# Four-layer gated decoder on 8 cores: fewer blocks and fewer stage ends

## The chip, the cores and the metric

One Trainium2 chip, all 8 of its cores. Every core runs the same program on its own 2 of the 16 sequences (layer 0 is computed for all 16 sequences on every core). Nothing is exchanged between the cores. The metric is the device time of the slowest core in microseconds.

## The reference, cut to what matters

Four layers, each a gated cross attention and a gated feed-forward part on `x` (16 x 56 x 128) with a context of 16 x 1500 x 128. Layer norm without gain runs ahead of each part, and what a part gives is added to `x` with a tanh gate:

```
for layer in 0..3:
    x = x + tanh(g_xattn[layer]) * attention_layer(layernorm(x), ctx)
    x = x + tanh(g_ffn[layer])   * feed_forward_layer(layernorm(x))
layernorm(x) = (x - mean) / sqrt(var + 1e-5)
```

Layer 0: attention over a few context rows, an 8-bit fake-quantised feed-forward part. Layers 1 and 2: 16-head attention over 1500 keys with a bias, then 10 experts (layer 1: 2 shared, 8 routed) and a slot memory with a GRU step (layer 2). Layer 3: attention with two sets of keys and inner norms, then 8 routed linear experts. Attention in layers 1 and 2 ends with a projection by `Wo`, the slot part with one by `wo`.

## The kernel before

All instructions are written out by hand, per engine, with semaphores. A stage is a function; `program` calls eight of them in order, each through `run_stage`: `layer0_attention`, `layer0_ffn`, `cross_attention` (layer 1), `layer1_ffn`, `cross_attention` (layer 2), `layer2_ffn`, `layer3_attention`, `layer3_ffn`; then `store_out`. Within a stage there are one to four blocks (`with nc.Block()`): a block holds one instruction stream for each engine, and the order inside a stream is the order written. At a block's end every engine drains and all five meet in a barrier before any goes on to the next block. At a stage's end `run_stage` also clears the stage's semaphores (one instruction on the GpSimd queue, line 279) and holds a second barrier of all engines (line 280).

Tokens of a core: 112 rows of `k.x_all[:, 0, :]` by 128 columns, one tile, so every norm and every projection of layers 1 to 3 is a short chain of small instructions from engine to engine. Three helpers matter here:

- `layer_norm` (line 416) has a block of its own: VectorE statistics (L357, L360), ScalarE square root (L382) and then `warm`, a one-column activation (L412) that makes ScalarE load the next function's table early, VectorE reciprocal and scaling (L364, L367), TensorE transpose (L399), VectorE copy to `k.xnT` (L375). TensorE runs filler matmuls meanwhile (`keep_clock`, L333). It stands ahead of `layer1_ffn`, `layer3_attention` and `layer3_ffn`. In the other stages the norm is already inside the main block.
- `project_and_add` (line 456) has a block of its own as well: TensorE matmul with the output weights (L471) and 4 fillers, ScalarE `warm` to the square root's table, VectorE bias (L484, where there is one) and gated add (L489). It stands behind both calls of `cross_attention` and behind `layer2_ffn`. In `layer2_ffn` its block also carries the last third of the DMAs that lay out layer 3's first keys (`C.lay_keys`, on the SyncE queue).
- In `layer1_ffn` the norm's block issues the loads of 4 experts; the main block issues 2 more, then the tiles of layer 2's bias (`side_rows<-in_fside`, `upcoming.sync_tokens_side`), and VectorE clamps each bias tile (`guard_bias`, L1293 and L1294) between its own steps.

The semaphores of the layer 1 context (`attention_context`, 23) and of layer 0's weights (`layer0_weights`, 6) are allocated ahead of the first stage and never cleared. By the allocations in the code the stages have 23, 13, 33, 9, 33, 27, 25 and 11 semaphores of their own, in order.

## Time and profile before

| | |
|---|---|
| median of 3 runs | 526.53 us (525.71 to 527.96) |
| the profiled execution's own time | 526.55 us |
| its span, slowest core (core 6) | 524.6 us |
| spans of the 8 cores | 520.0 to 524.6 us |
| busy share, TensorE / VectorE / ScalarE / GpSimd | 84% / 75% / 54% / 36% |
| DMA, mean over the span | 85 GB/s |

The profile is of the slowest core. Times of instructions are from the start of the span; some 2 us lie outside it (launch and end). TensorE's share contains the fillers. A busy share is an average over stages with different limits, so the stage ends are read one by one in the rows below: an engine's queue entries (names with a q behind them, such as POOLq) are the drains, semaphore events and clears, and the other rows are work.

### The profile page before, as it was taken

The page shows a single profiled execution, that of the slowest core. Times are in us where ns is not written, and L with a number is a line of the kernel's source. Part 1 is how long each engine was busy: PE and PEld are TensorE (multiplying, and loading weights), DVE is VectorE, ACT ScalarE, POOL GpSimd, SP SyncE. Part 2 cuts the span into 40 slices and gives each one's busy share as a digit, 9 for nine tenths or more (in the row PEclk, how much of TensorE's full clock was granted, in tenths as well). Part 3 has the DMA queues.
Part 4 walks back from the last instruction along what each step waited for, and adds up shares of the span by engine and source line. Part 5 has one row for each costly group of instructions (what it writes and reads, how often), then busy time and mean ns, then how long its engine had stood idle before and what let it go on. Part 6 is the DMA issues. An engine that isn't in the chain of part 4 may idle for free. (4 is left out here: it accounts for less than half of the span.)

```text
span 524.6 us, 10590 instructions; the slowest of 8 cores (520.0 to 524.6 us)
## 1 busy us (share of the span) xinstructions
PE 442.5 (84%) x4047; PEld 273.8 (52%) x4047; DVE 393.9 (75%) x891; ACT 280.7 (54%) x492; POOL 187.0 (36%) x210
## 2 busy tenths in 40 slices
PE   8899999997677788877857999997788778888865
PEld 3456766763233665754743677763445335454422
DVE  2675577977756887896776888745658999999954
ACT  3535334533625876873314779755437675546611
POOL 5317223721001632430001001005508899868810
PEclk9888888888877998898978799999889999999996
DMA  8701720084010054310999109500627260600000
GB/s 231 189 1 36 171 61 2 1 191 159 0 60 2 2 134 103 108 47 2 271 221 212 39 1 175 170 1 1 146 78 176 60 177 1 169 10 2 3 0 4
DMA packets 14397, 44.84 MB, mean 85 GB/s; under 512 B 2554, under 2 KB 2794, under 8 KB 14236
## 3 DMA queue, kind: packets, MB, share of 16 engines
q1 hardware_dynamic: 14348, 44.18, 33.8%
q8 instruction: 32, 0.52, 0.4%
q14 instruction: 17, 0.14, 0.1%
HBM read 25.10 MB, written 0.06 MB: 48 GB/s over the span
## 5 line engine op out<-in xcount | busy, mean ns | idle before, releaser
L333 PE MATMUL ps<-pick_rows 128*128 128x512 bf16 x175 | 54.0, 438 | 8.8 <-PEq L280 7.0
L2841 ACT ACTIVATE probs<-ps 125x896 f32<-125x896 f32 x48 | 43.9, 914 | 31.9 <-PE ps L2795 31.7
L2916 POOL TENSOR_TENSOR folded<-probs 125x448 f32<-125x448 f32 x48 | 54.6, 1137 | 7.4 <-ACT probs L2841 6.2
L2863 DVE TENSOR_REDUCE top<-ps 125x16 f32<-125x896 f32 x48 | 51.9, 1081 | 3.4 <-PE ps L2779 3.3
L2018 POOL TENSOR_SCALAR l2a_mask_T<-l2a_mask_T 125x672 f32<-125x672 int32 x2 | 3.8, 1893 | 88.4 <-DMA l2a_mask_T<-in_mask_T 44.3
L333 PEld LDWEIGHTS ps<-pick_rows 128*128 128x128 bf16 x175 | 18.3, 111 | 31.7 <-issue 22.5
L2795 PE MATMUL ps<-own_head,minus_top_T 128*128 128x448 bf16 x96 | 26.5, 357 | 7.5 <-ACT minus_top_T L2833 7.5
L1827 ACT ACTIVATE l1a_probs_T<-ps 125x448 f32<-125x448 f32 x48 | 23.1, 543 | 13.3 <-PE ps L1722 13.3
L412 ACT ACT_TABLE_LOAD x18 | 23.1, 1283 | 13.0 <-PEq L1664 10.4
L2875 DVE TENSOR_REDUCE sums<-folded 125x16 f32<-125x448 f32 x48 | 29.1, 607 | 0.3 <-POOL folded L2916 0.3
L2779 PEld LDWEIGHTS ps<-q_blocks,k_rows 128*128 128x128 bf16 x384 | 23.5, 98 | 10.1 <-issue 1.7
L2809 PE MATMUL ps<-probs,v_scaled 125*32 125x224 f32 x384 | 27.7, 362 | 1.1 <-POOL v_scaled L2926 1.1
L1900 DVE CUSTOM_DVE_ANT_0 parts_region<-ps,side_rows,l2a_row_floor 112x1000 f32<-112x1000 f32 x16 | 20.1, 1258 | 11.2 <-PE ps L1707 11.0
L1812 ACT ACTIVATE parts_region<-parts_region,xn_T 112x1500 f32<-112x1500 f32 x16 | 24.8, 1549 | 5.7 <-DVE xn_T L1906 5.6
L2779 PE MATMUL ps<-q_blocks,k_rows 128*128 128x112 bf16 x384 | 26.7, 213 | 0.7 <-PEq L2698 0.7
L1432 POOL TENSOR_SCALAR tok_tmp<-scratch 128x500 f32<-128x500 f32 x6 | 3.6, 604 | 66.4 <-ACT scratch L1326 66.4
L1827 ACT ACTIVATE l2a_probs_T<-ps 125x448 f32<-125x448 f32 x48 | 22.9, 542 | 6.3 <-PE ps L1722 6.3
L1722 PEld LDWEIGHTS ps<-const_pack,parts_region 112*125 112x125 f32 x192 | 24.6, 197 | 2.4 <-issue 0.9
L1722 PE MATMUL ps<-const_pack,parts_region 112*125 112x112 f32 x192 | 24.8, 281 | 0.0
L606 PE MATMUL ps<-side_rows 128*32 128x320 f32 x256 | 21.9, 485 | 1.3 <-DVE k_rows L800 0.9
L1705 PE MATMUL ps<-k_rows,l2a_q_blocks 96*112 96x500 bf16 x48 | 19.6, 408 | 3.8 <-DVE xn_T L1900 3.2
L2926 POOL TENSOR_TENSOR v_scaled<-v,rinv 125x128 f32<-125x128 f32 x48 | 19.5, 410 | 5.1 <-DVE rinv L2881 2.7
(415 smaller groups left out, 1118.9 us busy)
## 6 DMA issues: line engine op xcount, KB each, us to landing
k_rows<-parts_region SPq DMA_DIRECT2D x48, 187.5 KB, 11.4
k_rows<-k_parts SPq DMA_DIRECT2D x48, 187.5 KB, 3.7
side_rows<-in_fside SPq DMA_DIRECT2D x5, 656.2 KB, 22.6
parts_region<-in_ctxT SPq DMA_DIRECT2D x4, 750.0 KB, 5.8
experts<-in_experts SPq DMA_DIRECT2D x6, 384.0 KB, 6.4
side_rows<-in_fside SPq DMA_DIRECT2D x1, 1968.8 KB, 10.1
k_rows<-in_pack_l1a SPq DMA_DIRECT2D x2, 752.0 KB, 14.6
side_rows<-in_ctxT SPq DMA_DIRECT2D x2, 750.0 KB, 6.4
```

What stands on the lines that cost most here:

```text
L333: pe.matmul(k.ps[:, bank, 0:512], table[:, 0:128], table[:, 0:512], start=True, stop=True)
L412: act.activation(k.warmed[:, k.warms:k.warms + 1], k.c["eps"] if src is None else src, func)
L1722: ins = pe.transpose(ps[0:CH, T_BANK + g, j * TP:(j + 1) * TP], lg_at(t)[:, c * CH:(c + 1) * CH], k.ident[0:TP, 0:TP])
L1812: act.activation(lg_at(t), lg_at(t), ACT.Exp, bias=neg[:, u, t:t + 1], accum_out=sums[:, u, t:t + 1]).then_inc(p_ready, 1)
L1827: act.activation(pT[:, t // 2 % 2, g * GT:(g + n) * GT, t % 2 * TP:(t % 2 + 1) * TP].rearrange("p (g j) n -> p g j n", g=n), ps[0:CH, T_BA ...
L2779: ins = pe.matmul(pair_of(m)[:, a, at * TP:(at + 1) * TP], C.kx[:, n % SETS3, t, c * CH:c * CH + 128], qx[:, b, t, :], start=(at == 0), st ...
L2795: ins = pe.matmul(heads(pair_of(m)[:, a, :]), minus_T[:, m % SLOTS_S].rearrange("p a n -> p (a n)"), own_head[:, a * HEADS // 2:(a + 1) * ...
L2809: ins = pe.matmul(ps[32 * g:32 * g + 32, O_BANK, 0:GQ], vs[:, m % RING, 32 * g:32 * g + 32], pr[:, m % RING, g * GQ:(g + 1) * GQ], start=( ...
L2841: act.activation(pr[:, m % RING, :].rearrange("p (a n) -> p a n", a=2), pair_of(m)[0:CH], ACT.Exp).then_inc(exped, 1)
L2863: v.tensor_reduce(top[:, m % FOLD_RING, :].rearrange("p (a h) -> p a h", a=2), pair_of(m)[0:CH].rearrange("p a (h q) -> p a h q", q=S), X, ...
L2875: v.tensor_reduce(sums[:, m % RING, :], folded[:, m % FOLD_RING, :].rearrange("p (h q) -> p h q", h=HEADS), X, ALU.add).then_inc(sum_done, 1)
L2916: pool.tensor_tensor(folded[:, m % FOLD_RING, :].rearrange("p (h q) -> p h q", h=HEADS), z[:, :, 0:S // 2], z[:, :, S // 2:S], ALU.add).th ...
```

## The change

- `run_stages` takes several stages and ends them all with one clear and one barrier. It is called four times: layer 0's two stages; layer 1's attention (this call also clears the semaphores of the layer 1 context and of layer 0's weights, by `since`); layer 1's feed-forward part with layer 2's attention; layer 2's feed-forward part with both stages of layer 3. So of eight clears and barriers four are left; those behind `layer0_attention`, `layer1_ffn`, `layer2_ffn` and `layer3_attention` go.
- The three projections move to the end of the streams of the block ahead of them, with their `warm` at the end of ScalarE's stream. TensorE's projection now waits on semaphores for its inputs.
- The three norms with blocks of their own move to the head of the streams of the block behind them; TensorE then waits for `k.xnT` by semaphore.
- The DMA issues of those blocks move with them: in `layer1_ffn` all 6 experts are issued in one go, in `layer2_ffn` all three thirds of `C.lay_keys`.

The number of matmuls, vector steps, activations and DMAs does not change. The diff, cut to its core:

```diff
             with ExitStack() as scope1:
+                before_layer1 = k.nc.snapshot_sems()
                 P1 = attention_context(k, rows_scope, 1)
...
-                run_stage(k, lambda k, scope: layer0_attention(k, scope, P1, W0, P2))
-                run_stage(k, lambda k, scope: layer0_ffn(k, scope, W0, P1))
+                run_stages(k, lambda k, scope: layer0_attention(k, scope, P1, W0, P2),
+                           lambda k, scope: layer0_ffn(k, scope, W0, P1))
...
-                run_stage(k, lambda k, scope: cross_attention(k, scope, P1, P2))
+                run_stages(k, lambda k, scope: cross_attention(k, scope, P1, P2), since=before_layer1)
             P2.take_tokens_side(rows_scope)
-            run_stage(k, lambda k, scope: layer1_ffn(k, scope, P2))
             C = layer3_context(k)
-            run_stage(k, lambda k, scope: cross_attention(k, scope, P2, after=C))
+            run_stages(k, lambda k, scope: layer1_ffn(k, scope, P2),
+                       lambda k, scope: cross_attention(k, scope, P2, after=C))
...
-            run_stage(k, lambda k, scope: layer2_ffn(k, scope, C))
-            run_stage(k, lambda k, scope: layer3_attention(k, scope, C))
-            run_stage(k, lambda k, scope: layer3_ffn(k, scope, C))
+            run_stages(k, lambda k, scope: layer2_ffn(k, scope, C),
+                       lambda k, scope: layer3_attention(k, scope, C),
+                       lambda k, scope: layer3_ffn(k, scope, C))
...
-def run_stage(k, stage):
-
-    before = k.nc.snapshot_sems()
-    with ExitStack() as scope:
-        stage(k, scope)
+def run_stages(k, *stages, since=None):
+
+    before = since or k.nc.snapshot_sems()
+    for stage in stages:
+        with ExitStack() as scope:
+            stage(k, scope)
     k.nc.clear_and_free_semaphores(k.nc.allocated_since(before))
     k.nc.all_engine_barrier()
...
+def layer_norm_vector(v, k):
+
+    norm_vector_head(v, k, TILES)
+    norm_vector_turned(v, k, TILES, 0)
+
+
+def layer_norm_scalar(act, k):
+
+    norm_scalar_root(act, k, TILES)
+    warm(act, k, ACT.Exp)
+
+
+def layer_norm_tensor(pe, k):
+
+    keep_clock(pe, k, FILL_BANK, 4)
+    norm_tensor(pe, k, TILES, 0)
+    keep_clock(pe, k, FILL_BANK, 1)
+    pe.wait_ge(k.ln["moved"], k.ln_moves + 1)
...
+def project_tensor(pe, k, w, ready):
+
+    for sem, value in ready:
+        pe.wait_ge(sem, value)
+    pe.matmul(k.ps[0:TP, 0, 0:D], k.attT[:, 0:TP], w, start=True, stop=True).then_inc(k.proj["done"], 1)
+    keep_clock(pe, k, FILL_BANK, 4)
+
+
+def project_vector(v, k, gate, bias=None):
+
+    v.wait_ge(k.proj["done"], k.proj_calls + 1)
+    y, x, tmp = k.ps[0:TP, 0, 0:D], k.x_all[:, 0, :], k.tmp_a[:, 0, :]
+    if bias is not None:
+        v.tensor_tensor(tmp, y, bias[0:TP, :], ALU.add).then_inc(k.proj["biased"], 1)
...
+    v.scalar_tensor_tensor(out=x, in0=y, scalar=k.gate[:, gate:gate + 1], in1=x, op0=ALU.mult,
+                           op1=ALU.add).then_inc(k.proj["added"], 1)
...
@@ cross_attention, ends of the streams
             keep_clock(pe, k, FILL_BANK, 2)
+            project_tensor(pe, k, w["Wo"], [(s_free, 2 * HT * B), (att_moved, B)])
...
                 masked_share(B - 1)
+            warm(act, k, ACT.Sqrt)
...
             scale(B - 1)
+            project_vector(v, k, layer, w["bo"] if biased else None)
...
-    project_and_add(k, w["Wo"], layer, w["bo"] if biased else None)
@@ layer1_ffn
-    layer_norm(k, loads=loads)
...
-            load_late(sp, EXPERTS_NEXT, EXPERTS1 - ready)
+            load_late(sp, 0, EXPERTS1 - ready)
             upcoming.sync_tokens_side(sp)
...
+            layer_norm_tensor(pe, k)
             pe.wait_ge(pack_in, 16)
...
+            layer_norm_vector(v, k)
             upcoming.guard_bias(v, 1, 1)
@@ layer2_ffn
             C.values(pe, 0, 0)
+            project_tensor(pe, k, w["wo"], [(s["read_moved"], 1)])
...
             C.move_values(v, 0, 0)
+            project_vector(v, k, 6, w["bo"])
...
-            for part in range(PARTS - 1):
+            for part in range(PARTS):
                 C.lay_keys(sp, 0, part)
     norm_counted(k, TILES)
-    project_and_add(k, w["wo"], 6, w["bo"], sync=lambda sp: C.lay_keys(sp, 0, PARTS - 1))
```

In `layer3_attention` and `layer3_ffn` the call of `layer_norm` goes in the same way, and the load of `C.ffn_pack` moves into the next block's SyncE stream.

## Rows read from the trace of the kernel before

**Rows 1.** Span and mean granted clock of two of the eight cores
```profile
core 2: 520.0 us, clock 0.912
core 6: 524.6 us, clock 0.898
```

**Rows 2.** The eight clears at stage ends: duration in ns (min/median/max), first and last start
```profile
L279 POOLq EVENT_SEMAPHORE_RANGE_CLEAR  x8: 88/167/218, 128.2 to 521.9; - x8
```

**Rows 3.** The clears behind layer 1's attention and feed-forward part, same columns
```profile
L279 POOLq EVENT_SEMAPHORE_RANGE_CLEAR  x1: 218/218/218, 247.2 to 247.2; - x1
...
L279 POOLq EVENT_SEMAPHORE_RANGE_CLEAR  x1: 88/88/88, 275.2 to 275.2; - x1
```

**Rows 4.** Block end and stage end, layer0_attention (first two) and layer3_attention
```profile
L567 DVEq EVENT_SEMAPHORE  x1: 21/21/21, 128.1 to 128.1; - x1
...
L280 DVEq EVENT_SEMAPHORE  x1: 21/21/21, 128.6 to 128.6; - x1
...
L2944 DVEq EVENT_SEMAPHORE  x1: 21/21/21, 510.6 to 510.6; - x1
...
511.30 0.29 DVE L357 BATCH_NORM_STATS2 ln_bn_stats<-x_tok 112x6 f32<-112x128 f32 x1 [1.10 <-PEq L280]
```

**Rows 5.** Timeline, layer 1 attention into feed-forward: start, length, engine, line, [idle before]
```profile
244.82 0.21 DVE L1960 TENSOR_TENSOR att_T<-att_T,ps 128x56 f32<-128x56 f32 x1
...
245.33 1.28 ACT L412 ACT_TABLE_LOAD   x1 [4.81 <-PEq L1664]
...
245.36 0.44 PE L471 MATMUL ps<-l1a_out_weights,att_T 128*112 128x128 f32 x2 [0.30 <-PEq L1664]
...
245.64 1.03 PE L333 MATMUL ps<-pick_rows 128*128 128x512 bf16 x4
245.85 0.35 DVE L489 SCALAR_TENSOR_TENSOR x_tok<-ps,gate,x_tok 112x128 f32<-112x128 f32 x1 [0.82 <-PE ps L471]
246.62 0.20 ACT L412 ACTIVATE warmed<-const_pack 128x1 f32<-128x1 f32 x1
...
249.55 0.28 DVE L375 COPY xn_T<-ps 128x112 f32<-128x112 f32 x1 [0.41 <-PE ps L399]
...
250.37 0.33 PE L2117 MATMUL ps<-l1f_pack,xn_T 128*112 128x8 f32 x2 [0.65 <-PEq L419]
```

**Rows 6.** layer1_ffn: its windows row (busy us, clock, DMA share, GB/s), then timeline
```profile
246.00:275.00 29.00, 20.52 (x140) 16.01 (x137) 20.28 (x54) 8.91 (x20) 0.00 (x0) 0.91 0.90 220
...
262.45 0.55 DVE L1293 TENSOR_SCALAR tok_tmp<-side_rows 112x750 f32<-112x750 f32 x1 [1.90 <-DMA side_rows<-in_fside]
```

**Rows 7.** Timeline, end of layer 2's attention
```profile
356.65 0.22 DVE L1965 TENSOR_TENSOR att_T<-att_T,l2a_masked_values 128x56 f32<-128x56 f32 x1
...
357.15 1.28 ACT L412 ACT_TABLE_LOAD   x1 [5.58 <-PEq L1664]
...
358.45 0.20 ACT L412 ACTIVATE warmed<-const_pack 128x1 f32<-128x1 f32 x1
```

**Rows 8.** Timeline, layer2_ffn into layer3_attention
```profile
378.06 0.26 ACT L2312 ACTIVATE att_T<-ps 128x112 f32<-128x112 f32 x1 [2.77 <-PE ps L2276]
378.95 0.69 DVE L2640 TENSOR_TENSOR v<-ps,side_rows 125x512 f32<-125x512 f32 x1 [1.45 <-PE ps L2597]
...
380.44 0.29 DVE L484 TENSOR_TENSOR tok_tmp<-ps,side_rows 112x128 f32<-112x128 f32 x1 [0.80 <-PE ps L471]
380.77 0.35 DVE L489 SCALAR_TENSOR_TENSOR x_tok<-tok_tmp,gate,x_tok 112x128 f32<-112x128 f32 x1
...
382.37 0.30 DVE L357 BATCH_NORM_STATS2 ln_bn_stats<-x_tok 112x6 f32<-112x128 f32 x1 [1.25 <-PEq L280]
...
384.08 0.63 PE L333 MATMUL ps<-pick_rows 128*128 128x512 bf16 x1
...
385.02 0.74 PE L2702 MATMUL ps<-xn_T,side_rows 128*128 128x112 f32 x2 [0.30 <-PEq L419]
```

**Rows 9.** Timeline, the first work of layer3_ffn's main block
```profile
513.94 0.51 PE L2420 MATMUL ps<-side_rows,xn_T 128*112 128x8 f32 x2 [0.30 <-PEq L419]
```

More of the change, by code:

```diff
@@ L453, in own_banks @@
     return banks(ps, first, TILES)
[L456 to L490 removed]
+def project_tensor(pe, k, w, ready):
[8 more added lines that the diff above has]
+        v.tensor_tensor(tmp, y, bias[0:TP, :], ALU.add).then_inc(k.proj["biased"], 1)
+        k.proj_biased += 1
+        v.wait_ge(k.proj["biased"], k.proj_biased)
+        y = tmp
+    v.scalar_tensor_tensor(out=x, in0=y, scalar=k.gate[:, gate:gate + 1], in1=x, op0=ALU.mult,
+                           op1=ALU.add).then_inc(k.proj["added"], 1)
+    k.proj_calls += 1
 def layer0_attention(k, scope, P, W0, P2):
```

70 lines of the change are left out of this document (14 added, 56 removed).

## The prediction

> **What bounds the kernel now.** I read the spans and clocks of the cores first [rows 1]: the time is that of core 6, the core with the lowest granted clock, and the others lie up to 4.6 us below it. The page's busy shares name no single bound (they stand in the table above), so I went on to what the change touches: the queue entries at the stage ends [rows 2 to 4], and the timeline across each place where a block ends [rows 5, 7, 8, 9]. The reader is to see there that all five engines stop, and that what runs between two stops is a chain of short steps from engine to engine. Such a stop is never hidden: nothing else is in flight when the last engine arrives. The only thing that goes on meanwhile is DMA, so I read last where compute waits for a DMA after such a place. There is one in the stretch, in layer1_ffn [rows 6].
>
> **Price of a stage end.** Behind layer0_attention the block's own barrier lets the engines go at 128.1 and the stage end's at 128.6 [rows 4]: 0.5 us. Behind layer3_attention the block lets go at 510.6 and work starts at 511.30; less some 0.1 us from release to work, as the first work here starts 0.06 to 0.1 us behind a release, that is 0.6 us. Part of this is the clear. It takes 218 ns for the 33 semaphores of a cross attention and 88 ns for the 9 of layer1_ffn [rows 3], so 40 ns and 5.4 ns a semaphore. Without its clear a stage end costs 0.34 us by the first place (23 semaphores, 0.16) and 0.43 by the other (25, 0.17); I take 0.38. The four that go give 0.54 (23 semaphores), 0.47 (9), 0.56 (27) and 0.55 (25), together 2.12 us.
>
> The clears that stay grow, since the semaphores of the joined stages are cleared later: +23 x 5.4 ns = 0.12 behind layer0_ffn, +9 = 0.05 behind layer 2's attention, +52 = 0.28 at the end. Behind layer 1's attention come 29 that were never cleared, +0.16. No row has a clear of more than 33 [rows 2]; from below this growth is nothing (one instruction whatever the count, against which speak the two lengths), from above the straight line, 0.61 in all, and should a set fall apart into two ranges some 0.1 more each. I take the line.
>
> **Projection behind layer 1's attention** [rows 5]. `att_T` is ready at 245.03; the block barrier lets TensorE start L471 at 245.36. With a semaphore wait it starts at about 245.09 (a step of one engine follows another's within 0.05 to 0.1 us). What ends the projection's block is not the sum, though: ScalarE loads a table for 1.28 us and ends at 246.82, TensorE's fillers end at 246.67, the add at 246.20. Moved into the block ahead, ScalarE's load lies in the 4.81 us in which it was idle. Then TensorE is last: 245.09 + 1.31 (L471 to the end of the fillers) = 246.40. Gain 0.42, less the longer clear 0.16: 0.26.
>
> **Norm ahead of layer1_ffn.** `xn_T` is copied by 249.83 and TensorE goes on at 250.37, so 0.47 us are to be had by waiting on the semaphore instead (249.90). They are not kept. SyncE starts the expert loads and behind them the bias tiles at the stage's start, the DMA engines are 90% busy over the stage, and at 262.45 VectorE has waited 1.90 us for a bias tile [rows 6]. That tile comes when the bytes ahead of it are through; the stage starts 0.26 earlier in its own terms and so does the tile, and VectorE only waits 0.47 longer. That SyncE issues the last two experts without a stop changes little while the queue ahead is full. So 0; the upper bound is 0.47, the lower nothing, as no step is added.
>
> **Projection behind layer 2's attention** [rows 7]. Same form: ready at 356.87, TensorE from 356.93, fillers to 358.24 in place of ScalarE's end at 358.65. Gain 0.41, less 0.05 for the clear: 0.36.
>
> **layer2_ffn into layer3_attention** [rows 8]. This is the largest. `att_T` is ready at 378.32, but TensorE is in the value matmuls until about 378.9 and VectorE in L2640 until 379.64; both stay ahead of the projection in their streams. L471 then starts at 378.97 and its result is there at 379.45, behind L2640; so bias and add run from 379.68 for 0.68 us (L484's start to L489's end in the rows) to 380.36. ScalarE's table load from 378.36 ends with its activation at 379.85, the fillers at about 380.3. With 0.28 us from VectorE's end to the next block's first work (356.87 to 357.15 in [rows 7]) the norm starts at 380.64 in place of 382.37: 1.73, in which the stage end's 0.56 is contained. In the norm TensorE's filler ends at 384.71 and L2702 starts at 385.02; without the barrier 384.77, so 0.25. Together 1.98. SyncE's last two key DMAs, which stood behind the barrier, now go out some 4 us earlier; nobody waits for them in the trace, and what is issued ahead of them is done.
>
> At this place the rows and a rule part ways. The table load takes 1.28 us and the activation behind it starts at once (245.33 and 246.62 [rows 5]). The Trainium skill, in ScalarE: Activation LUTs, "What ACT_TABLE_LOAD costs", adds a drain of some 1.38 us to the load, 2.66 us for a switch; by that, ScalarE would end at 381.2 and be last, and the gain here would be 0.85 smaller. The trace does not agree, and the sum goes by the rows.
>
> **Norm ahead of layer3_ffn** [rows 9]. As before L2702, TensorE has 0.30 us of idle ahead of L2420, of which 0.24 goes. With the stage end's 0.55: 0.79.
>
> **Sum.** 0.54 - 0.12 (layer 0) + 0.26 (into layer1_ffn) + 0.47 (behind it) + 0.36 (behind layer 2's attention) + 1.98 + 0.79 (layer 3) - 0.28 (the end) = 4.00 us. The profiled execution took 526.55 us, 0.02 from the median 526.53; so 522.5 us. With the terms at their other ends (no growth of the clears and the 0.47 kept: +1.08; stage ends at 0.43 without their clears: +0.2) the gain is 5.3; with stage ends at 0.34 (-0.16), two ranges in each of the four clears that stay (-0.4) and 0.5 less at layer2_ffn, should the last third of the key DMAs or a fetch at the branch hold its block's end, it is 2.9. That is 521.2 to 523.6 from the costs alone. The runs of before lie 2.2 us apart.
>
> **Rivals.**
> 1. The time comes back behind the stops. The DMAs start at a stage's start and shift with it, so a wait for them gives back only what compute gained since, as in layer1_ffn. If a bias tile also held layer 2's attention, the 0.47 behind layer1_ffn would be lost there; if something other than the norm's chain held the start of layer 3's attention (its keys, or GpSimd's tables), all but some 0.3 of the 1.98. For it: the DMA engines at 90% in layer1_ffn [rows 6]. Against: no other DMA wait stands in the trace there. Both lost: 4.0 - 0.5 - 1.7 = 1.8, so 524.7.
> 2. The granted clock moves, the rival on the other side. Core 2 has clock 0.912 and 520.0 us, core 6 0.898 and 524.6 [rows 1]: 3.3 us for each 0.01. The stops are also rests for TensorE, and every later stage meets the clock's changes at other moments. A fall of 0.012 on the slowest core eats the 4.0 us; from 0.020 on the kernel is slower by over 0.5%: a fall of 0.022 gives 522.5 + 7.3 = 529.8. Against: fewer gaps speak rather for a higher clock, and 0.022 is more than the distance between the two cores. A rise is as possible, and gives 520 or less.
> 3. The switch of tables costs what the skill's rule says, as a delay in ScalarE that the rows don't show; the mechanism here is that ScalarE becomes the last engine of layer2_ffn's block. Worked out from rows: its load would have to end 0.5 us later than they show before anything moves, and a second load's length (1.28) on top gives 0.8 less: 523.3.
> 4. More than forecast: the tile in layer1_ffn lands early and the clears do not grow: 521.4 or less.
>
> **Numbers.** My forecast (gain 2.9 to 5.3) 0.60; rival 1, 0.18; rival 2, 0.10, of which 0.04 beyond the point where it is slower; rival 3, 0.04; rival 4 or a better clock, 0.08. A change under 0.5% (2.6 us) is not told from none here. Faster: 0.60 + 0.04 + 0.08 and little of the others: 0.73; same 0.23; slower 0.04. The range takes in rival 1 on the one side and a small clock gain on the other: 520.2 to 524.8.
>
> **What would show it.** In the changed profile: 4 entries of line 279's clear in place of 8, the longest near 0.38 us (62 and 63 semaphores); the waits on the stage end's barrier shorter by four; L471 within 0.1 us of `att_T`; the wait for the bias tile in layer1_ffn near 2.4 in place of 1.90 us; from L2312's end to L357 of layer 3's norm 2.3 us in place of 4.05, to L2702 4.7 in place of 6.7. I am wrong if the clears take far longer, if a DMA wait stands in layer 2's attention or ahead of layer 3's first scores, or if the mean clock of the slowest core moves by 0.01 or more.

## The result, and the profile after

The changed kernel took 522.35 us, the median of 5 runs (522.0 to 524.69), beside 526.67 us for 5 runs of the kernel before (525.71 to 527.96). The ratio is 0.9906 with a 95% interval of 0.9881 to 0.9932. Timed again on another chip it gave 0.9898 (0.9884 to 0.9913). The forecast was 522.5 us. The absolute medians differ between groups of runs, since each group ran on a chip of its own, and a ratio leaves out the runs in which one die was disturbed; so ratios are compared below. Both gains, 4.95 and 5.4 us, are larger than the 4.0 that were forecast; the second by more than its interval (4.6 to 6.1).

The profiled run took 522.1 us; its slowest core is now core 1. These are its span and that of the fastest core, from the view of the cores; they answer to [rows 1]:

```profile
core 0: 515.4 us, clock 0.919
core 1: 520.3 us, clock 0.905
```

The clears, one entry each on core 1 (duration in ns, then the start); they answer to [rows 2, 3]:

```profile
L281 POOLq EVENT_SEMAPHORE_RANGE_CLEAR  x1: 228/228/228, 152.4 to 152.4; - x1
...
L281 POOLq EVENT_SEMAPHORE_RANGE_CLEAR  x1: 370/370/370, 246.0 to 246.0; - x1
...
L281 POOLq EVENT_SEMAPHORE_RANGE_CLEAR  x1: 262/262/262, 356.5 to 356.5; - x1
...
L281 POOLq EVENT_SEMAPHORE_RANGE_CLEAR  x1: 372/372/372, 517.7 to 517.7; - x1
```

Four in place of eight, one range each. The line of 40 ns and 5.4 ns a semaphore gives 234, 375, 267 and 380 ns for 36, 62, 42 and 63 of them. It holds to within 8 ns, though the longest clear before had 33. The drain ahead of a clear on GpSimd's queue took 64 to 100 ns in the kernel before and takes 97 to 146 ns here, so it grows as well.

The place with the largest term, from layer2_ffn into layer3_attention, in the timeline of core 1; it answers to [rows 8]:

```profile
375.71 0.27 ACT L2291 ACTIVATE att_T<-ps 128x112 f32<-128x112 f32 x1 [2.81 <-PE ps L2254]
375.99 1.28 ACT L414 ACT_TABLE_LOAD   x1
...
376.40 0.38 PE L454 MATMUL ps<-side_rows,att_T 128*112 128x128 f32 x2
...
376.60 0.69 DVE L2623 TENSOR_TENSOR v<-ps,side_rows 125x512 f32<-125x512 f32 x1 [1.45 <-PE ps L2580]
...
377.20 0.28 DVE L463 TENSOR_TENSOR tok_tmp<-ps,side_rows 112x128 f32<-112x128 f32 x1
377.29 0.20 ACT L414 ACTIVATE warmed<-const_pack 128x1 f32<-128x1 f32 x1
377.52 0.35 DVE L467 SCALAR_TENSOR_TENSOR x_tok<-tok_tmp,gate,x_tok 112x128 f32<-112x128 f32 x1
...
378.20 0.29 DVE L359 BATCH_NORM_STATS2 ln_bn_stats<-x_tok 112x6 f32<-112x128 f32 x1 [0.32 <-PEq L2199]
...
380.02 0.27 DVE L377 COPY xn_T<-ps 128x112 f32<-128x112 f32 x1 [0.41 <-PE ps L401]
...
380.35 0.48 PE L2688 MATMUL ps<-xn_T,side_rows 128*128 128x112 f32 x2
```

The order is the one that the prediction laid out: the projection waits behind the value matmuls (376.40), bias and addition behind L2623 (377.20, 377.52), and the next block starts 0.33 us after the addition's end. From `att_T`'s end (375.98) to the norm it takes 2.22 us, in place of 4.05 (2.3 was foretold), and to the first q matmul 4.37 in place of 6.7 (4.7 was foretold).

Layer 1's attention into its feed-forward part, which answers to [rows 5]:

```profile
243.97 0.21 DVE L1941 TENSOR_TENSOR att_T<-att_T,ps 128x56 f32<-128x56 f32 x1
...
244.32 0.44 PE L454 MATMUL ps<-l1a_out_weights,att_T 128*112 128x128 f32 x2
...
248.56 0.27 DVE L377 COPY xn_T<-ps 128x112 f32<-128x112 f32 x1 [0.41 <-PE ps L401]
...
248.89 0.36 PE L2092 MATMUL ps<-l1f_pack,xn_T 128*112 128x8 f32 x2
```

The projection starts 0.14 us behind `att_T` (the sum had 0.06), the router 0.06 us behind the norm's copy.

The wait for the bias tile in layer1_ffn, which answers to the last row of [rows 6], and the store at the end:

```profile
262.49 0.55 DVE L1272 TENSOR_SCALAR tok_tmp<-side_rows 112x750 f32<-112x750 f32 x1 [3.57 <-DMA side_rows<-in_fside]
```

```profile
516.97 0.29 DVE L2468 TENSOR_TENSOR x_tok<-x_tok,ps 112x128 f32<-112x128 f32 x1
518.35 0.37 SPq L343 DMA_DIRECT2D out<-x_tok  x1
```

Over the eight cores the wait for that tile was 1.0 to 4.1 us before (median 1.87) and is 1.8 to 3.6 us after (median 2.49; 2.21 in the second comparison's profile). The cores lie further apart than the medians.

Since one core's span holds much besides the change, the table sets the places side by side. Each number is the median over eight cores of the time between two named instructions in their timelines. The last three columns are of the three experiments with one part each, which come next.

| from ... to | forecast gain | before | after | ends only | projections only | norms only |
|---|---|---|---|---|---|---|
| 1. layer0_attention's last statistics to layer0_ffn | 0.54 | 1.22 | 0.66 | 0.66 | 1.22 | 1.22 |
| 2. layer0_ffn's addition to layer 1's attention | -0.12 | 1.39 | 1.19 | 1.19 | 1.39 | 1.40 |
| 3. layer 1: `att_T` to the norm | 0.26 | 2.69 | 2.56 | 2.90 | 2.36 | 2.70 |
| 4. that norm to the router's matmul | 0.47, lost in 5 | 2.65 | 2.16 | 2.65 | 2.65 | 2.16 |
| 5. router's matmul to layer1_ffn's addition | -0.47 | 23.09 | 22.93 | 22.56 | 23.49 | 23.25 |
| 6. layer1_ffn's addition to layer 2's attention | 0.47 | 2.06 | 1.54 | 1.61 | 1.94 | 2.06 |
| 7. inside layer 2's attention, to `att_T` | 0 | 80.21 | 79.67 | 79.67 | 80.29 | 80.33 |
| 8. layer 2: `att_T` to the norm | 0.36 | 2.68 | 2.42 | 2.74 | 2.67 | 2.67 |
| 9. layer2_ffn: `att_T` to layer 3's norm | 1.73 | 4.01 | 2.21 | 3.43 | 2.80 | 4.00 |
| 10. that norm to the first q matmul | 0.25 | 2.65 | 2.16 | 2.65 | 2.65 | 2.16 |
| 11. first q matmul to layer3_attention's addition | 0 | 124.89 | 125.19 | 124.88 | 125.81 | 124.91 |
| 12. that addition to layer3_ffn | 0.55 | 1.11 | 0.84 | 0.55 | 1.11 | 1.11 |
| 13. its norm to the router's matmul | 0.24 | 2.65 | 2.16 | 2.65 | 2.65 | 2.16 |
| 14. last addition to the store | -0.28 | 0.73 | 1.08 | 1.08 | 0.73 | 0.73 |

Places 1 and 12 answer to [rows 4], 3 and 4 to [rows 5], 8 to [rows 7], 13 to [rows 9]. Places 4, 10 and 12 to 14 agree over nearly all cores to 0.02 us. Place 5 hangs on the arrival of DMAs and varies by some 3 us from core to core. Places 7 and 8 are of two or three sizes, by TensorE's granted clock on the core, as the next section shows.

The table leaves out the time up to place 1 (127.8 us before and 127.4 after) and the insides of four stages. Three of these hardly move or move by less than they differ between cores (medians before and after: layer0_ffn 23.71 and 23.71, layer2_ffn 18.86 and 18.67, layer3_ffn from its router to the last addition 7.58 and 7.31 us). Layer 1's attention takes 89.8 and 91.1 us, with some 3 us between the cores of one kernel. So a total over the places is good to about 1 us, no better.

One difference stands behind the last place. From the store's issue to the end of the span it takes 2.3 to 2.4 us on every core before and 2.0 us after. The work is the same, but SyncE's drain starts 0.47 us behind its branch in place of 0.17. Core 6 before, then core 1 after:

```profile
L338 SPq COMPARE_BRANCH  x1: 33/33/33, 523.9 to 523.9; - x1
L338 SPq DRAIN  x1: 67/67/67, 524.4 to 524.4; - x1
```

```profile
L340 SPq COMPARE_BRANCH  x1: 33/33/33, 519.9 to 519.9; - x1
L340 SPq DRAIN  x1: 7/7/7, 520.1 to 520.1; - x1
```

That is 0.34 us more for the change, which no term of the forecast has. Of the fourteen traces here only that of the kernel before and that of one variant of it (the norm's block without its table load) have this gap, so every comparison with the kernel before should contain it.

### The profile page after: what moved, and what is told of

Its sections match the earlier page's. It is cut to its first block and busy times, and to the rows that moved or that the text cites. A ratio compares the mean times of both kernels' runs of the same rounds, so it can differ in the third digit from the quotient of the medians.

```text
span 520.3 us, 10477 instructions; the slowest of 8 cores (515.4 to 520.3 us)
## 1 busy us (share of the span) xinstructions
PE 438.0 (84%) x4047; PEld 273.4 (53%) x4047; DVE 393.9 (76%) x891; ACT 280.6 (54%) x492; POOL 187.0 (36%) x210
## 5 line engine op out<-in xcount | busy, mean ns | idle before, releaser
L335 PE MATMUL ps<-pick_rows 128*128 128x512 bf16 x175 | 49.5, 409 | 6.8 <-PEq L282 2.0
L1701 PEld LDWEIGHTS ps<-const_pack,parts_region 112*125 112x125 f32 x192 | 23.3, 188 | 2.2 <-issue 0.7
L1701 PE MATMUL ps<-const_pack,parts_region 112*125 112x112 f32 x192 | 23.5, 272 | 0.0
L1684 PE MATMUL ps<-k_rows,l2a_q_blocks 96*112 96x500 bf16 x48 | 18.4, 384 | 5.5 <-DVE xn_T L1881 4.9
L384 ACT ACTIVATE ln_stat<-ln_moments,const_pack 112x1 f32<-112x1 f32 (+1 forms) x8 | 2.4, 296 | 36.1 <-DVE ln_moments L362 32.9
```

Of the source, the lines that this page charges most:

```text
L335: pe.matmul(k.ps[:, bank, 0:512], table[:, 0:128], table[:, 0:512], start=True, stop=True)
L1701: ins = pe.transpose(ps[0:CH, T_BANK + g, j * TP:(j + 1) * TP], lg_at(t)[:, c * CH:(c + 1) * CH], k.ident[0:TP, 0:TP])
```

## The experiments

**One part alone.** The three parts of the change were each put alone into the kernel before; together they are the changed kernel. First the joined stage ends:

```diff
-                run_stage(k, lambda k, scope: layer0_attention(k, scope, P1, W0, P2))
-                run_stage(k, lambda k, scope: layer0_ffn(k, scope, W0, P1))
+                run_stages(k, lambda k, scope: layer0_attention(k, scope, P1, W0, P2),
+                           lambda k, scope: layer0_ffn(k, scope, W0, P1))
...
-            run_stage(k, lambda k, scope: layer2_ffn(k, scope, C))
-            run_stage(k, lambda k, scope: layer3_attention(k, scope, C))
-            run_stage(k, lambda k, scope: layer3_ffn(k, scope, C))
+            run_stages(k, lambda k, scope: layer2_ffn(k, scope, C),
+                       lambda k, scope: layer3_attention(k, scope, C),
+                       lambda k, scope: layer3_ffn(k, scope, C))
```

> The kernel before with only the joined stage ends: four clears with a barrier in place of eight stage ends; the projections and the three norms stay in blocks of their own. Nothing of the computation is left out. Theory 1 (the parts add, each at its own boundary): joined ends behind layer0_attention, layer1_ffn, layer2_ffn and layer3_attention give about 0.5 us each; the longer clears that stay cost 0.12, 0.16, 0.05 and 0.28 us, so the kernel is about 1.5 us (0.3%) below the kernel before, near 525.1 us. In the trace the stretch from the last addition of layer0_attention to the start of layer0_ffn falls from 1.22 to about 0.65 us, that from layer1_ffn's addition to the next attention from 2.06 to about 1.5; the stretch from the first norm's start to the first router or q matmul stays at 2.65 us at all three norms. Theory 2 (the gain of the full change came from the clock and the slowest core, or from one part alone): the stretches fall and the whole time does not move, or it falls by about 4 us here. Apart: the gap on GpSimd's queue at the end of layer0_ffn (0.4 us before, none after the full change) is here if it belongs to a layout of the code, or gone if it belongs to the clear.

Measured: ratio 0.9947 (0.9924 to 0.9969), that is -2.8 us (-1.6 to -4.0). The stretches fell by 0.56 (place 1), 0.45 (6), 0.58 (9) and 0.56 us (12). Two gains were not forecast: 0.20 at place 2 and 0.54 inside layer 2's attention (7). With the longer clears (3, 8, 14) the table without place 5 sums to 2.3 us (0.43%), and to 2.6 with the program's end, inside the interval; the forecast's 1.5 us lies just below it.

The 0.54 us are the clock. These are the first 4 us of layer 2's attention on core 0 of the kernel before and core 1 of the changed one (window, busy us by engine, granted clock, DMA share, GB/s):

```profile
275.43:279.43 4.00, 3.97 (x12) 1.74 (x13) 2.79 (x7) 1.79 (x4) 1.89 (x1) 0.53 1.03 207
```

```profile
275.07:279.07 4.00, 2.97 (x15) 1.42 (x16) 2.94 (x8) 2.14 (x4) 1.89 (x1) 1.00 1.03 224
```

On core 0 TensorE stays at its lower level (1.2 GHz) until 3.8 us into the stage, and place 7 takes 80.21 us; on core 1 it is at the higher one (2.4 GHz) from the start, and it takes 79.65. Over all traces the size of place 7 follows this. In the five traces without the joined ends the clock is still low after 2 us on 18 of 40 cores (80.05 to 81.4 us); in the nine with joined ends on none of 72. Some cores of both kinds lose 0.5 to 1.2 us to a fall of 6.8 us that starts 12 to 15 us into the stage. The shortest time, 79.65 to 79.70, is the same with and without; 8 of the 40 cores reach it without the joined ends, 56 of the 72 with them. Why the clock comes back earlier no run tells.

Then the projections:

```diff
@@ project_and_add() ahead of a block of its own, now in the block that makes att_T
+            project_tensor(pe, k, w["wo"], [(s["read_moved"], 1)])
...
+            warm(act, k, ACT.Sqrt)
...
+            project_vector(v, k, 6, w["bo"])
...
-    project_and_add(k, w["wo"], 6, w["bo"], sync=lambda sp: C.lay_keys(sp, 0, PARTS - 1))
```

> The kernel before with only the projections moved into the preceding block (layer-1 attention, layer-2 attention, layer2_ffn with the start of layer 3); all eight stage ends and the norm blocks stay. Nothing of the computation is left out. Theory 1: one block end and start less in front of each projection: 0.42 us, 0.41 us and 1.2 us (layer2_ffn's attention tile to the first projection matmul, 1.64 to 0.42 us), about 2.0 us together (0.4%), near 524.6 us. In the trace the first two stretches from the last attention tile to the projection fall by 0.17 to 0.4 us, the third by 1.2 us; the norm stretches stay at 2.65 us. Theory 2 (clock, slowest core, or one part alone): the third stretch does not fall without the joined end, and the time stays within 0.2% of before.

Measured: ratio 0.9974 (0.9964 to 0.9985), -1.4 us. The block ends gave 0.33 (place 3) and 1.21 us (9), but in the median place 8 only 0.01 where 0.41 was expected, and place 11 cost 0.92 us that no theory had. At place 8 it is the clock of half the cores: four took 2.36 us, 0.32 less than before, and on the other four TensorE's mean granted clock was 0.54 to 0.62 and its fillers took 0.63 instead of 0.38 us, so they took 3.0 to 3.4. The loss at place 11 is the clock too, in the rows of core 0 (window, busy us by engine, then the granted clock, DMA share and GB/s); the windows are the 2.7 us ahead of the first q matmul and the 3.3 us behind it:

```profile
379.95:382.65 2.70, 1.56 (x6) 0.51 (x7) 1.26 (x5) 1.78 (x3) 0.00 (x0) 1.00 0.53 137
382.65:385.95 3.30, 3.30 (x21) 3.29 (x22) 1.84 (x6) 0.35 (x1) 0.00 (x0) 0.53 0.17 69
```

TensorE is at 0.53 there, about its lower level of 1.2 GHz. The kernel before has 1.00 in the same two windows on seven of its cores; on core 6 it has 0.55 and 0.85. In this profile five of eight cores took 7.4 to 8.7 us from the first q matmul to the first reduction behind it, the other three 6.46; in the kernel before all have 6.45 to 6.75, in the changed kernel 6.48 to 6.64. Without place 5 the places sum to 0.7 us with that loss and to 1.6 without it, and the program's end adds 0.34; the measured 1.4 lies between.

And the three norms:

```diff
-    layer_norm(k)
...
+            layer_norm_tensor(pe, k)
...
+            layer_norm_scalar(act, k)
...
+            layer_norm_vector(v, k)
...
+    norm_counted(k, TILES)
```

> The kernel before with only the three norms moved into the following block; all eight stage ends and the projection blocks stay. Nothing of the computation is left out. Theory 1: each of the three stretches from the norm's start to the first matmul behind it falls from 2.65 to 2.16 us, since ScalarE's table load and warm activation no longer end ahead of a barrier; the one in front of layer1_ffn is swallowed by the wait for the bias tile, whose stretch from the router grows from 12.05 to about 12.5 us, so the kernel gains 2 x 0.49 = 1.0 us (0.2%), near 525.6 us. Theory 2: if the norm in front of layer1_ffn counted as well, the gain would be 1.5 us; if the clock or the slowest core made the gain, the stretches fall and the time does not.

Measured: ratio 0.9958 (0.9926 to 0.9989), -2.2 us (-0.6 to -3.9). All three stretches went from 2.65 to 2.16 us; the two of layer 3 give 1.0 us, 1.3 with the program's end, inside this wide interval. The three ratios multiply to 0.988; counted once instead of three times, the program's end makes that 0.989. The changed kernel has 0.9906 and 0.9898: within their intervals the parts add, and none carries the gain alone.

**What held the norm's block.** The forecast took 0.24 to 0.25 us for the barriers behind layer 3's two norms, and they gave 0.49. In this variant, of which there is one run, the activation that loads the next table early is gone from the norm's block of the kernel before:

```diff
             norm_scalar_turned(act, k, tiles, 0)
-            warm(act, k, func)
```

> The kernel before without the one-column ScalarE activation that loads the next table at the end of each norm's block; the table is loaded where it is first used instead. Nothing of the result is left out. In question is what held the barrier at the end of the three norm blocks in the kernel before, where the stretch from the norm's start to the first matmul behind it is 2.65 us. Theory 1 (ScalarE's table load of 1.28 us and the activation behind it, which end 2.35 us after the norm's start, are last): without them the barrier waits for TensorE's filler and VectorE's copy, which end 2.0 to 2.1 us after the start, and the stretch falls by about 0.24 us, to 2.4 us, the term that the prediction used for the block end alone. Theory 2 (a block end costs 0.49 us by itself): the stretch stays at 2.65 us.

Measured: 2.42 us in front of layer1_ffn and 2.43 in front of layer 3's attention, the forecast's term exactly; in front of layer3_ffn the median stayed at 2.64, to which we come below. Timeline of core 1 in this run, the norm of layer 3 starting at 380.32:

```profile
381.94 0.38 PE L333 MATMUL ps<-pick_rows 128*128 128x512 bf16 x1
382.14 0.28 DVE L375 COPY xn_T<-ps 128x112 f32<-128x112 f32 x1 [0.41 <-PE ps L399]
...
382.74 0.45 PE L2701 MATMUL ps<-xn_T,side_rows 128*128 128x112 f32 x2 [0.41 <-PEq L419]
```

And with the norm in the following block, from the run with the norms only (norm at 382.42), where ScalarE's load no longer holds anybody:

```profile
384.25 0.28 DVE L375 COPY xn_T<-ps 128x112 f32<-128x112 f32 x1 [0.41 <-PE ps L399]
384.58 0.20 ACT L412 ACTIVATE warmed<-const_pack 128x1 f32<-128x1 f32 x1
...
384.58 0.47 PE L2697 MATMUL ps<-xn_T,side_rows 128*128 128x112 f32 x2
```

The copy ends 2.1 us after the norm's start in both, the table load and its activation at 2.36. So the old barrier waited 0.24 us for ScalarE and cost 0.25 itself. The stretch in front of layer3_ffn fits the same account. Core 1, the norm starting at 510.12:

```profile
511.83 0.63 PE L333 MATMUL ps<-pick_rows 128*128 128x512 bf16 x1
...
512.77 0.51 PE L2419 MATMUL ps<-side_rows,xn_T 128*112 128x8 f32 x2 [0.30 <-PEq L419]
```

TensorE's mean granted clock is 0.56 from the norm to the router there; the last filler takes 0.63 us in place of 0.38 and ends 2.35 us after the norm's start, just when ScalarE had ended before. So it is on five of the eight cores; the three at full clock fell to 2.42 or 2.43. In front of layer 3's attention three cores are at the lower clock and stayed at 2.65, the other five are at 2.42. The barrier waits for the last of ScalarE and TensorE, and both have to be early for the gain.

The whole run took 528.6 us: place 11, where the table is now loaded at its first use, is 1.4 us longer.

**The swallowed norm.** Is it the fourth bias tile that takes back what is gained ahead of layer1_ffn? Here its DMA goes out ahead of three of the late experts:

```diff
-            load_late(sp, 0, EXPERTS1 - ready)
+            load_late(sp, 0, 3)
+            upcoming.load_bias(sp, SIDE_EARLY, SIDE_EARLY)
+            load_late(sp, 3, EXPERTS1 - ready)
```

The changed kernel itself was timed in the same group, and is the measure for it:

> The changed kernel itself, timed again beside the kernel before and beside the three variants of it in this group, so that these can be set against it on one chip. Theory 1 (the parts add): ratio to the kernel before near 0.991, as in the first comparison (0.9906), and equal within the intervals to the product of the three single parts (0.9947 x 0.9974 x 0.9958 = 0.988). Theory 2 (much of the gain was a good chip state): a ratio of 0.995 or above.

Measured: ratio 0.9898 (0.9884 to 0.9913), median 521.57 us.

> The changed kernel with the fourth bias tile of layer1_ffn issued on SyncE's queue behind three of the six late experts, where it stood behind all six. Nothing of the computation is left out. Theory 1 (the wait for that tile swallows what is gained ahead of it): the tile no longer ends the stretch; VectorE's wait of 1.9 us in the kernel before and 3.6 us on the slowest core after goes, or shrinks below 1 us, and the time falls by 1 to 2.8 us (0.2 to 0.5%) below the changed kernel. Theory 2 (the late experts behind it are needed as early): the wait moves to the first expert that now arrives later, and the time stays within 0.1%.

Measured: ratio 0.9875 (0.9851 to 0.9900), median 520.27 us, 1.3 below the changed kernel. Core 1, the fourth tile's row and that of the next one:

```profile
260.54 0.54 DVE L1272 TENSOR_SCALAR tok_tmp<-side_rows 112x750 f32<-112x750 f32 x1
...
266.46 0.55 DVE L1272 TENSOR_SCALAR tok_tmp<-side_rows 112x750 f32<-112x750 f32 x1 [1.60 <-DMA side_rows<-in_fside]
```

The fourth tile is no longer waited for; the fifth is, for 0 to 1.6 us (median 0.75, where the fourth cost 2.2 to 2.5). From the norm's start to layer1_ffn's addition it takes 24.24 us on the mean of 24 cores (three traces with this edit), against 25.62 +- 0.12 with the norm in the block and the old order of DMAs (48 cores of six traces) and 25.74 +- 0.17 with the norm in its own block (32 cores of four); the +- are standard errors over cores, and the means of single traces differ more (25.4 to 26.0 in the first group, 24.9 to 26.0 in the second). So moving the norm gave 0.12 +- 0.21 us there, which leans to nothing and does not by itself rule out the 0.49. What shows that it was swallowed is the row itself: on all 16 cores of the two kernels VectorE stands still for at least 1.0 us until the tile lands, so what comes ahead of it can't move what comes behind unless the DMA moves. Moving the DMA gave 1.4 us, far more than the error.

**The last block.** The store's block and the clear ahead of it, taken out:

```diff
-    k.nc.clear_and_free_semaphores(k.nc.allocated_since(before))
-    k.nc.all_engine_barrier()
...
+        @block.sync
+        def _(sp):
+            sp.wait_ge(bias_added, 1)
+            sp.dma_start(k.out, k.x).then_inc(k.stored, 16)
+            sp.wait_ge(k.stored, 16)
```

(The two lines are left out for the last group of stages alone.)

> The changed kernel without the last clear with its barrier and without the block of the store; SyncE stores the output in layer3_ffn's own block, as soon as the last addition has counted its semaphore. Nothing of the computation is left out. Theory 1 (block ends cost what the chain of waits shows): from the last addition to the store 1.41 us now and about 0.1 us then, so the time falls by about 1.3 us (0.25%), to a ratio near 0.988 against the kernel before. Theory 2 (the end of the program waits for something that takes as long anyway): the store starts earlier and the time stays within 0.1%.

Measured: from the end of the last addition to the store 0.02 to 0.03 us on every core, in place of 1.08, a gain of 1.05 at that place. (The expectation's 1.41 was counted from the end of the addition ahead of the last, which adds 0.33 to both.) The ratio is 0.9889 (0.9863 to 0.9915) against 0.9898: the step in the trace is plain, that of the time is not told from none by these runs alone.

> Both edits of the two runs before this one in one kernel: the fourth bias tile behind three late experts, and the store in the last stage's block. Nothing of the computation is left out. Theory 1: the gains add, about 3.5 us (0.7%) below the changed kernel at most, ratio near 0.984 against the kernel before. Theory 2 (the time is set by the granted clock, and earlier work is given back): no more than the larger one of the two.

Measured: ratio 0.9855 (0.9829 to 0.9882), median 518.97 us, 2.6 below the changed kernel timed beside it. The two places give 1.4 + 1.05 = 2.45 us. The expected 3.5 took the whole wait on the slowest core for the gain, without the wait for the next tile. Its end on core 1:

```profile
512.62 0.29 DVE L2468 TENSOR_TENSOR x_tok<-x_tok,ps 112x128 f32<-112x128 f32 x1
512.94 0.36 SPq L2392 DMA_DIRECT2D out<-x_tok  x1
```

**A gap that moves.** At place 12 the joined end gave 0.56 us alone and 0.27 in the full change, at place 2 a gain of 0.20 stood where a loss was forecast. The entries of GpSimd's queue show why. Behind layer0_ffn, first the kernel before (core 6), then the changed one (core 1), drain and the barrier's events:

```profile
L280 POOLq EVENT_SEMAPHORE  x2: 17/17/17, 153.6 to 153.7; - x2
L280 POOLq DRAIN  x1: 34/34/34, 153.1 to 153.1; - x1
```

```profile
L282 POOLq EVENT_SEMAPHORE  x2: 17/17/17, 152.7 to 152.8; - x2
L282 POOLq DRAIN  x1: 34/34/34, 152.6 to 152.6; - x1
```

The first event starts 0.43 us after the drain's start in the one and 0.08 us in the other. At the end of layer3_attention's last block it is the other way round. The kernel before has 510.5 and 510.6 for the two events; the changed kernel:

```profile
L2933 POOLq EVENT_SEMAPHORE  x2: 17/17/17, 507.2 to 507.6; - x2
...
L2933 DVEq EVENT_SEMAPHORE  x1: 21/21/21, 507.7 to 507.7; - x1
```

GpSimd has nothing to do in this block, and every engine waits for its second event. Eight tiny instructions were put there for it:

```diff
+        @block.gpsimd
+        def _(pool):
+            for i in range(8):
+                pool.memset(pad[:, i:i + 1], 0.0)
```

> The changed kernel with 8 tiny memsets more on GpSimd at the end of layer3_attention's last block, where GpSimd has nothing to do otherwise. Nothing of the computation is left out. In question is the gap of 0.4 us between the last two events of GpSimd's queue at that block's end (507.2 and 507.6 us in the changed kernel), which in the kernel before stood at another block's end (153.1 to 153.6 us). Theory 1 (the gap belongs to where the instructions lie in GpSimd's stream): with 8 instructions ahead of it, it moves or vanishes at this block's end, and the stretch from the last addition to layer3_ffn's start falls from 0.84 to about 0.5 us. Theory 2 (it is a fixed cost of this block's end): gap and stretch stay at 0.4 and 0.84 us. The whole time moves by less than 0.1% by either.

Measured: place 12 at 0.55 us, and this row on core 1:

```profile
L2934 POOLq EVENT_SEMAPHORE  x2: 17/17/17, 505.7 to 505.8; - x2
```

> The changed kernel with 24 tiny memsets more on GpSimd at the end of layer3_attention's last block, where eight of them took the stretch from the last addition to layer3_ffn's start from 0.84 to 0.55 us. Nothing of the computation is left out. Theory 1 (the gap of 0.4 us belongs to where the instructions lie in GpSimd's stream): with other 16 instructions more it lies at any place, most likely not at this end again, so 0.55 us, and if so the gap is met ahead of the end, where GpSimd is idle. Theory 2 (GpSimd was late at this end for want of work just before): 0.55 us on all cores as with eight, and the gap is nowhere else.

Measured: 0.55 us as well, events at 505.2 and 505.3. With eight or with 24 instructions ahead the gap is gone from this end, so it is no fixed cost of the barrier. But it is not gone from the program. The memsets on core 1 of this run:

```profile
498.07 0.14 POOL L2938 MEMSET pad<- 128x1 f32 x2 [2.25 <-POOLq L2739]
498.42 0.81 POOL L2938 MEMSET pad<- 128x1 f32 x22 [0.20 <-issue]
```

They start 0.03 to 0.04 us after one another, save the third, which starts 0.31 us after the second and waits for nothing that the profile shows. With eight memsets it is the third as well, on all eight cores of both kernels. In the changed kernel the gap stood ahead of the third entry of GpSimd's queue in this block too (drain, event, event). So it goes with a place in GpSimd's stream, as the first theory had it, and not with GpSimd's having been idle for 7 us; the memsets have drawn it forward to where nobody waits. Behind layer0_ffn the runs separate less: the gap stands there in the five traces without the joined ends and in none of the nine with them, and joining the ends both moves the instructions in the stream and changes the clear.

ScalarE has such a gap too, in layer 3's attention. Core 0, the kernel before and the changed one:

```profile
406.92 0.68 ACT L2604 ACTIVATE side_rows<-ps,side_rows 128x500 f32<-128x500 f32 x1 [1.79 <-PE ps L2587]
407.70 0.62 ACT L2615 ACTIVATE k_parts<-side_rows 128x500 bf16<-128x500 f32 x1
```

```profile
399.38 0.68 ACT L2587 ACTIVATE side_rows<-ps,side_rows 128x500 f32<-128x500 f32 x1 [1.79 <-PE ps L2570]
400.43 0.62 ACT L2598 ACTIVATE k_parts<-side_rows 128x500 bf16<-128x500 f32 x1 [0.37 <-ACT side_rows L2587]
```

The second activation starts 0.37 us behind the first's end in place of 0.10, once in the stage, 24.0 us after the first q matmul. It does so on all eight cores of each of the eight traces of kernels that hold the full change, and on none of the 48 of the six others. This is place 11's 0.30: it takes 125.2 us in the traces with the gap and 124.9 in the one with the norms only.

**The clock behind the norm.** One filler more in the norm's block, in the kernel with the projections only:

```diff
-            keep_clock(pe, k, FILL_BANK, 4)
+            keep_clock(pe, k, FILL_BANK, 5)
```

> The run with only the projections moved, with five filler matmuls in place of four at the start of each norm's block. Nothing of the computation is left out. With four, five of eight cores showed a granted clock near half behind the norm of layer 3, and 7.4 us or more from the first q matmul to the first reduction, against 6.46 us on the three others and on nearly every core of the kernel before. Theory 1 (what the engine did just ahead of that moment decides): with 0.2 us more of filler the stretch is 6.5 us on more of the cores, all eight if the idle stretch ahead of the transpose is what counts. Theory 2 (the cause lies elsewhere, in the longer idle stretch ahead of the norm or in the program's place in time): again about half of the cores show 7.4 us. The first q matmul itself starts no later by either.

Measured, in one run: 6.45 to 6.47 us on all eight cores. The same two windows of core 0, which answer to those above:

```profile
381.67:384.37 2.70, 1.77 (x8) 0.61 (x8) 1.26 (x5) 1.78 (x3) 0.00 (x0) 1.00 0.62 175
384.37:387.67 3.30, 2.86 (x37) 2.67 (x38) 1.92 (x6) 0.35 (x1) 0.00 (x0) 1.00 0.11 43
```

TensorE was busy for 1.77 of the 2.7 us in place of 1.56, and the clock stayed at 1.00. It was not free everywhere: in front of layer3_ffn's router the median rose from 2.65 to 2.92 us, by the five cores that were at the lower clock there (2.85 to 3.12); the three at full clock stayed at 2.65. The changed kernel, with four fillers and 1.56 us busy, keeps 1.00 behind the norm of layer 3 as well, so the busy time of this window alone does not decide it.

**All that the readings point to.**

> The changed kernel with the bias tile behind three late experts, the store in the last stage's block, and the eight memsets on GpSimd at the end of layer3_attention: the three edits that the readings point to, in one kernel. Nothing of the computation is left out. Theory 1 (they add): 1.14 us of the bias tile, 1.06 us of the store and 0.29 us of the gap, 2.5 us (0.5%) below the changed kernel, ratio near 0.985 against the kernel before. Theory 2 (the gains are given back at the clock): ratio of 0.988 or above.

Measured: ratio 0.9849 (0.9807 to 0.9890), median 520.44 us. Place 12 is at 0.55 and place 14 at 0.02. Against the kernel with the two edits (0.9855) the difference is too small for these runs. The best shown is 1.5% below the kernel before, 0.4 to 0.5% below the changed one.

## Why the prediction was right, and where it was off

The mechanism was right for the stage ends, the projections and the DMA that swallows one norm; at layer 3's norms it had the wrong engine last, and the gaps and the clock's 0.54 us it did not have. That the time came out at 522.35 us for 522.5 is partly luck. Summed over the table's places, with the 0.12 of the pooled cores for 4 and 5 together, the change is worth 4.7 us, and 5.1 with the program's end. The first comparison gives 4.95 us by its ratio (3.6 to 6.3), 4.3 by its medians, the second 5.4 (4.6 to 6.1). So the forecast of 4.0 was about 1 us short, and some of its errors cancelled: it was too low by 0.54 at place 7, 0.49 at layer 3's norms, 0.34 at the program's end and 0.32 at place 2, and too high by 0.30 at place 11, 0.28 at place 12 and 0.2 at the projections of layers 1 and 2.

- **Stage ends, as sized at three of four places.** 0.56, 0.52 and, with the ends alone, 0.58 (place 9) for forecasts of 0.54, 0.47 and 0.56. At the fourth (place 12) the term was 0.55 and the change gave 0.27; the runs showed 0.56 with the joined ends alone, and 0.29 lost to GpSimd's gap that had come there.
- **Clears.** The straight line held to 8 ns for up to 63 semaphores, and no set fell apart into two ranges. What it left out is the drain ahead of the clear, which grew too: at the end 0.35 was lost for 0.28, at place 3 0.21 for 0.16. Place 2 still gained 0.20 where -0.12 was forecast: the same gap had stood there and left. I had read the price of the stage end at two places without it and did not look at the other six.
- **Projections.** Place 3 gave 0.13 for 0.26, place 8 gave 0.26 for 0.36, place 9 gave 1.80 for 1.73. The form was right each time. The step from `att_T` to the projection was taken as 0.06 us and is 0.14, so a projection in the block gave 0.33 and 0.32 for 0.42 and 0.41. At place 8, on cores at full clock, the four kernels have 2.68, 2.74 (ends), 2.36 (projections) and 2.43 us (both): the parts add there.
- **The norms of layer 3, mis-sized.** "In the norm TensorE's filler ends at 384.71 and L2702 starts at 385.02" set 0.25 for each. That core, core 6, was the one of eight whose TensorE was at its lower clock there (0.54 from 382.37 to 385.02): its filler took 0.63 us and ended at 2.35 us after the norm's start, level with ScalarE's 2.36. On the other seven the filler took 0.38 and ended at 2.01, and the last one was ScalarE's table load and activation; without them the stretch falls by 0.24, with the barrier gone too by 0.49. Two norms, 0.49 us more than forecast. ScalarE's rows, which the prediction did not read at this place, would have shown it. In front of layer1_ffn I had taken 0.47, since there I went from the copy's end to the router's start.
- **The norm ahead of layer1_ffn, as forecast.** Little or nothing was kept: 0.12 +- 0.21 us of 0.49. The wait rose from a median of 1.87 to 2.49 us (2.4 was foretold for core 6), but on the slowest core to 3.57, and it differs by 2 to 3 us between cores, so the nearness to 2.4 is chance. With the tile's DMA earlier, 1.4 us came back.
- **Not forecast.** 0.54 us inside layer 2's attention, which comes with the joined ends and is TensorE's clock; 0.34 at SyncE's gap behind the store; and 0.30 lost at ScalarE's gap in layer 3.
- **Rival 1** (a DMA takes it back at further places) did not come: neither layer 2's attention nor the start of layer 3's has a new wait. **Rival 2** (the clock): over the runs of the second comparison the mean clock of all cores was 0.9075 after and 0.904 before, and the mean span 517.9 and 522.6 us. By the 3.3 us for each 0.01 this would be 1.2 of 4.7 us. It did come, in part: 0.54 us of the places' sum are the clock, read directly at place 7, and without them the places and the program's end give 4.5. On the slowest core the mean clock went from 0.898 to 0.905 in the profiles and from 0.897 to 0.905 in the second comparison, just under the 0.01 that the prediction had named as a sign of being wrong. Whether the clock gave more than the 0.54, in the long stretches that the table leaves out, the runs do not tell. With the projections alone the clock did take 0.92 us at one place, on five cores of eight. **Rival 3**, the rule of the Trainium skill (ScalarE: Activation LUTs, "What ACT_TABLE_LOAD costs") of a 1.38 us drain on top of the load: the load at 375.99 takes 1.28 us and its activation starts at 377.29, 0.02 us behind it, ahead of VectorE's addition; the trace does not agree, and place 9 gave the full 1.80. **Rival 4** (more than forecast) is where the places point, by 0.7 us and 1.1 with the program's end, though by other terms than it named.

## What to carry to other kernels

Read each barrier on several cores and name the engine that arrives last; a term read on one core, whose TensorE was at its lower clock, was half its size here. Look at the granted clock of each core before a stretch of the same work is compared: it explained several differences here that looked like effects of the edits. Where a step is moved ahead of a DMA wait, its gain is gone until the DMA is issued earlier; the wait's own size is an upper bound for what that gives, since the next tile then waits (1.4 of 2.2 to 2.5 us here). And a change of code can shift gaps of 0.3 to 0.4 us from one place to another on engines whose work it does not touch, so a forecast of 1% made of half-microsecond terms should leave room for some of them in either direction.

## What was not expected of the hardware

- Gaps of 0.28 to 0.4 us on the queues of GpSimd, ScalarE and SyncE at fixed points of the program, the same on every core, which come, go and move when instructions are added or removed elsewhere. Eight one-column memsets took one away from a barrier and met it themselves, between the second and the third. What makes them stays open.
- TensorE's granted clock fell from 1.00 to 0.53 for about 3 us on five of eight cores in one version, after a stretch in which the engine was busy for 1.56 of 2.7 us, and stayed at 1.00 on all eight with 0.2 us more of work in it, but also on all eight of the changed kernel with the same 1.56 us.
- On the 112 cores of fourteen traces layer 2's attention, from its norm's start to `att_T`, took 79.65 to 79.70 us where the granted clock came back early and had no long fall (with one exception, 80.0), and 0.4 to 1.7 us more elsewhere. In the traces with joined stage ends there were no late returns (18 of 40 cores without, 0 of 72 with).
- A clear of a range of 62 or 63 semaphores takes 370 ns, on the same line as one of 9 (88 ns): 40 ns and 5.4 ns each.
